# Low rank products of the q, k and v projections on 128 rows padded with zeros

### What is the reference?

```python
def _lora_proj(h, Wb, A, Bm, scale):          # rank R = 16, scale = 1/16
    return h @ Wb.T + h @ A.T @ Bm.T * scale

Q = _lora_proj(h, wq, qA, qB, lora_scale)     # h: normed x, 2048 wide
K = _lora_proj(h, wk, kA, kB, lora_scale)
V = _lora_proj(h, wv, vA, vB, lora_scale)     # 16 heads of 128
...
scores = jnp.einsum('bhqd,bhkd->bhqk', Q, K) / math.sqrt(DH)
```

### What does the change do?

The first operand of each low rank product is kept in full tiles of 128 rows that are zero except for its own 16 rows; q, k and v have a tile each (q has none for the first 512 rows). GpSimd clears `lb_s` and the eight tiles at the start, ahead of its first loads. Lines 568 and 584 then read all 128 rows of both operands. ScalarE makes two or three scalings of 16x512 for each s1 unit where it made one of 96x512. To make room, the ring of normed tiles has three places instead of four, and `diag` moves.

```diff
--- before.py
+++ after.py
@@ -219,6 +219,7 @@
         smax_s = sb("smax", [128, 8], F32)
         gring = sb("gring", [128, 1536], BF16)
         zspare = sb("zspare", [128, 1024], BF16)
+        s1x = sb("s1x", [128, 512], BF16)
         pU_t = es.enter_context(nc.psum_tensor("pU", [128, 1536], F32))
         pL_t = es.enter_context(nc.psum_tensor("pL", [128, 1024], F32))
         pM_t = es.enter_context(nc.psum_tensor("pM", [128, 512], F32))
@@ -255,7 +256,10 @@
                                                 sem("a_s1"), sem("a_rot"))
         a_vev, a_fw, a_exp, a_pt, a_ao = (sem("a_vev"), sem("a_fw"), sem("a_exp"), sem("a_pt"),
                                           sem("a_ao"))
+        a_s1p = sem("a_s1p")
         a_s1o, a_aff, a_g, a_zh = sem("a_s1o"), sem("a_aff"), sem("a_g"), sem("a_zh")
+
+        g_z = sem("g_z")
         block = es.enter_context(nc.Block())
 
 
@@ -294,7 +298,10 @@
         ostage = [at(b, 2048).bitcast(F32) for b in OSTAGE]
 
         lb_s = rx[:, 0:2048]
-        s1_s = rx[:, 2048:3584]
+
+        s1_k = [rx[:, 2048 + n * 512: 2560 + n * 512] for n in range(3)]
+        s1_v = [rx[:, 13824:14336], s1x, gring[:, 1024:1536]]
+        s1_q = [None, gring[:, 0:512], gring[:, 512:1024]]
 
         def rot_buf(n):
             return rx[:, 3584 + (n % 4) * 512: 4096 + (n % 4) * 512]
@@ -303,7 +310,7 @@
             return rx[:, 5632 + f * 128: 5760 + f * 128]
 
         def xn_buf(i):
-            return rx[:, 7680 + (i % 4) * 2048: 9728 + (i % 4) * 2048]
+            return rx[:, 7680 + (i % 3) * 2048: 9728 + (i % 3) * 2048]
 
         masks_s = rx[:, 7680:10880]
         ebuf = [rx[:, 10880:11520], rx[:, 11520:12160]]
@@ -316,7 +323,7 @@
         down_s = [rx[:, 4096 + t * 1024: 5120 + t * 1024].bitcast(F32) for t in range(8)]
         dtmp = [rx[:, 12288:13312].bitcast(F32), rx[:, 13312:14336].bitcast(F32)]
 
-        diag = [gring[:, q * 256:(q + 1) * 256].bitcast(F32) for q in range(4)]
+        diag = [zspare[:, q * 256:(q + 1) * 256].bitcast(F32) for q in range(4)]
 
         def gbuf(n):
             return gring[:, (n % 3) * 512:(n % 3) * 512 + 512]
@@ -484,6 +491,10 @@
 
 
         def prog_gpsimd(gp):
+            gp.memset(lb_s, 0.0).then_inc(g_z, 1)
+            for x in s1_k + s1_v + s1_q[1:]:
+                gp.memset(x, 0.0).then_inc(g_z, 1)
+            gp.wait_ge(g_z, 9)
             gp.dma_start(out=loraA_s, in_=loraA_d).then_inc(d_la, 16)
             gp.dma_start(out=loraO_s, in_=loraO_d).then_inc(d_la, 16)
             for n in range(3):
@@ -565,8 +576,9 @@
                         if half == 0:
                             t.wait_ge(d_lb, 48)
                             t.wait_ge(a_s1, chunk // 4 + 1)
-                        mm = t.matmul(dst, s1_s[64:80, chunk * 128:chunk * 128 + 128],
-                                      lb_s[64:80, g * 256:(g + 1) * 256], start=False, stop=True)
+                        c0 = chunk % 4 * 128
+                        mm = t.matmul(dst, s1_v[chunk // 4][:, c0:c0 + 128], lb_s[:, g * 256:(g + 1) * 256],
+                                      start=False, stop=True)
                         if half == 1:
                             mm.then_inc(t_un, 1)
                     return
@@ -579,9 +591,9 @@
                         continue
                     t.wait_ge(d_lb, 48)
                     t.wait_ge(a_s1, hc // 512 + 1)
-                    r = 0 if kind == "q" else 32
                     hd = 2 * g + a
-                    t.matmul(bank(bk), lb_s[r:r + 16, hd * 128:(hd + 1) * 128], s1_s[r:r + 16, hc:hc + 512],
+                    t.matmul(bank(bk), lb_s[:, hd * 128:(hd + 1) * 128],
+                             (s1_q if kind == "q" else s1_k)[hc // 512],
                              start=False, stop=True).then_inc(t_un, 1)
 
             def scores(i):
@@ -991,7 +1003,13 @@
                 n, bk = CNT[u], IDX[u] % 3
                 s.wait_ge(t_un, IDX[u] + 1)
                 if u[0] == "s1":
-                    s.mul(s1_s[0:96, u[2] * 512:(u[2] + 1) * 512], bank(bk)[0:96, :], 1.0 / 16.0).then_inc(a_s1, 1)
+                    s.wait_ge(g_z, 9)
+                    sg = u[2]
+                    if sg >= 1:
+                        s.mul(s1_q[sg][0:16, :], bank(bk)[0:16, :], 1.0 / 16.0).then_inc(a_s1p, 1)
+                    s.mul(s1_v[sg][64:80, :], bank(bk)[64:80, :], 1.0 / 16.0).then_inc(a_s1p, 1)
+                    s.wait_ge(a_s1p, (1, 3, 5)[sg])
+                    s.mul(s1_k[sg][32:48, :], bank(bk)[32:48, :], 1.0 / 16.0).then_inc(a_s1, 1)
                 elif u[0] == "v":
                     if n % 6 == 0 and u[1] >= 2:
                         s.wait_ge(t_av, 16 * (u[1] - 1))
@@ -1044,8 +1062,8 @@
                         s.activation(col(SD2, i - 3, 4), col(QQ, i - 3, 4), AF.Sqrt, bias=eps_rms).then_inc(a_sd2, 1)
                     s.wait_ge(v_nm, i + 1)
                     s.wait_ge(d_x[i % 3], 16 * (i // 3 + 1))
-                    if i >= 4:
-                        s.wait_ge(t_tr, i - 3)
+                    if i >= 3:
+                        s.wait_ge(t_tr, i - 2)
                     s.activation(xn_buf(i), xstage[i % 3], AF.Identity, bias=col(NMR, i),
                                  scale=col(RSTD, i)).then_inc(a_xn, 1)
                 for n in AFTER.get(i - 1, []):
```

### What does the profiler show before the change?

How to read it: one execution, slowest core, us unless ns; L and a number is a source line. 1 busy time by engine, 2 the same in 40 slices (tenths; PEclk the granted TensorE clock), 3 DMA queues, 4 the chain that set the end, 5 groups by cost and what they waited for, 6 DMA issues and landing times.

```text
span 2251.1 us, 32357 instructions; the slowest of 8 cores (2238.1 to 2251.1 us)
## 1 busy us (share of the span) xinstructions
PE 2154.9 (96%) x11672; PEld 1066.2 (47%) x11672; DVE 843.0 (37%) x1619; ACT 573.6 (25%) x939; POOL 71.8 (3%) x139
## 2 busy tenths in 40 slices
PE   2879999999999999999999999999999799999999
PEld 1535566556656533444444444444444344444444
DVE  6647774554454421112141214431422493010101
ACT  2545555555556500111111111111111100000000
POOL 0000000000000000000000000000000000000000
PEclk9999999999999989999999999999999899999999
DMA  8332243222123666333333333333333533636461
GB/s 223 103 68 42 39 119 65 44 38 41 37 53 86 147 172 146 74 75 75 75 75 75 75 75 75 75 76 75 76 75 75 111 77 84 140 90 136 92 137 52
DMA packets 40599, 195.29 MB, mean 87 GB/s; under 512 B 4800, under 2 KB 5312, under 8 KB 23296
## 3 DMA queue, kind: packets, MB, share of 16 engines
q0 software_dynamic: 18992, 134.95, 32.5%
q1 hardware_dynamic: 21456, 58.29, 7.9%
HBM read 307.18 MB, written 20.97 MB: 146 GB/s over the span
## 4 chain that ended last, share of the span: by engine, by line
PE 94%; DVE 2%; ACT 1%; issue 1%; DMA 1%; SPq 0%; DVEq 0%; ACTq 0%
PE pU L765 20%; PE pL L765 13%; PE pU L577 12%; PE pU L562 7%; PE pM L765 6%; PE pU L785 6%; PE pU L637 4%; PE pN L785 4%; PE pL L785 4%; PE pM L785 2%; PE pU L796 2%; PE pL L595 2%; PE pN L620 2%; PE pM L606 2%; PE pN L796 1%
## 5 line engine op out<-in xcount | busy, mean ns | idle before, releaser
L765 PE MATMUL pU<-rx,rw 128*128 128x512 bf16 x2064 | 457.8, 380 | 4.1 <-DMA rx<-x1scr 4.1
L765 PEld LDWEIGHTS pU<-rx,rw 128*128 128x128 bf16 x2064 | 202.2, 98 | 249.2 <-issue 7.1
L577 PE MATMUL pU<-big,rw 128*128 128x512 bf16 x1280 | 311.7, 379 | 0.0
L765 PE MATMUL pL<-rx,rw 128*128 128x512 bf16 x1360 | 303.8, 379 | 0.0
L964 DVE SCALAR_TENSOR_TENSOR big<-pU,wscup_su,gring 128x512 bf16<-128x512 f32 x86 | 64.6, 751 | 443.0 <-ACT gring L1092 425.9
L765 PEld LDWEIGHTS pL<-rx,rw 128*128 128x128 bf16 x1360 | 133.1, 98 | 160.5
L562 PE MATMUL pU<-rw,big 128*128 128x256 bf16 x1536 | 199.1, 274 | 0.0
L903 DVE CUSTOM_DVE_ANT_0 pL<-pL,rx 128x640 f32<-128x640 f32 x128 | 106.5, 832 | 172.4 <-PE pL L596 172.4
L577 PEld LDWEIGHTS pU<-big,rw 128*128 128x128 bf16 x1280 | 116.2, 98 | 109.8 <-issue 1.4
L785 PE MATMUL pU<-rw,big 128*128 128x512 bf16 x552 | 150.2, 381 | 16.1 <-DVE big L954 16.1
L562 PEld LDWEIGHTS pU<-rw,big 128*128 128x128 bf16 x1536 | 141.5, 98 | 25.6 <-issue 0.6
(11 more groups left out here) (161 smaller groups left out, 1956.0 us busy)
## 6 DMA issues: line engine op xcount, KB each, us to landing
rw<-wupT POOLq DMA_DIRECT2D x32, 1024.0 KB, 8.9
rw<-wgT POOLq DMA_DIRECT2D x32, 1024.0 KB, 10.4
rw<-wdT POOLq DMA_DIRECT2D x32, 1024.0 KB, 8.8
big<-xs SPq DMA_DIRECT2D x8, 1024.0 KB, 5.9
rw<-wkT POOLq DMA_DIRECT2D x8, 1024.0 KB, 8.4
rw<-wvT POOLq DMA_DIRECT2D x8, 1024.0 KB, 8.4
rw<-wqT POOLq DMA_DIRECT2D x8, 1024.0 KB, 8.5
big<-xs SPq DMA_DIRECT2D x16, 512.0 KB, 20.2
```

The lines of the kernel that those rows point to most:

```text
L577: t.matmul(bank(bk), wslot(s, f * 256 + a * 128, f * 256 + a * 128 + 128), h_tile(f, hc, 512), start=(f == 0), stop=False)
L765: mm = t.matmul(bank(r % 6), wslot(s, c0, c0 + 128), x1_tile(f, half * 512, 512), start=(f == 0), stop=(f == 15))
```

### How fast was the old version?

| quantity | value |
|---|---|
| median of 3 runs | 2255.42 us (2252.54 to 2400.53) |
| the profiled execution: its own time | 2252.64 us |
| the profiled execution: span of the slowest core | 2251.1 us (8 cores: 2238.1 to 2251.1) |
| TensorE (PE) busy | 2154.9 us, 96% |
| VectorE (DVE) busy | 843.0 us, 37% |
| ScalarE (ACT) busy | 573.6 us, 25% |
| GpSimd (POOL) busy | 71.8 us, 3% |
| share of PE in the chain that ended last | 94% |
| ScalarE's scaling of one s1 result, 96x512 (line 994) | 0.59 us |

### What did the forecast say?

The prediction took TensorE to bound the kernel where the change acts. From 2255 us it took 35 us for the gaps and added 2 us for the start-up, giving 2222 us, between 2212 and 2242.

### Did it help?

New time over old: 0.9899, so faster.

Compared fast for fast the ratio of the changed kernel to the one before is 0.9899, 95% interval [0.9864, 0.9935]; on a kernel of about 2254 us that is 23 us. In six of eight executions of the changed kernel and two of six of the one before, the cores of one die had a much lower clock; they are left out of the ratio, which so rests on two executions of the changed kernel. Those two took 2233.82 us (the profiled one) and 2225.85 us.

What follows compares the result with a forecast made beforehand.

Steps and rivals of the forecast that it cites:

- The reason given: At the closing low rank matmuls: TensorE loses about 0.10 us ahead of each 16-row matmul and 0.10 behind; 128 rows remove both.
- The pipe seems to drain when the number of rows in use changes: At the closing matmuls of q, k and v: switching between 128 and 16 rows causes both gaps, about 0.10 us each.
- The strongest rival: At the closing matmuls: gaps belong to source tile change and accumulation close; nothing won, about 2258 us; no chance of its own.
- 176 x 0.20 = 35 us: Over all 176 closing matmuls: both gaps go, saving 35 us, all on TensorE's path.
- the other engines have slack enough to follow: Attention stage: VectorE with 324 us and ScalarE with 320 us of work in 576 us can follow a faster TensorE.
- 2 us for nine clears on GpSimd and the extra scalings: Start-up: clears ahead of GpSimd's loads and extra ScalarE scalings of about 0.59 us cost 2 us in all.
- The milder case of the forecast: Denser matmuls lower the granted clock a little and part of the gain is given back, about 2235 us; no chance given.

### Why was the prediction right?

**The main cause.** The forecast was 2222 us, between 2212 and 2242; the ratio of 0.9899 [0.9864, 0.9935] puts the changed kernel near 2231 us. The reason given holds: in the kernel before, TensorE lost 0.10 us ahead of each 16-row matmul and 0.10 behind it, 176 times, and reading 128 rows takes both away. The attention stage, with 154 of them, went from 538.1 to 511.0 us on six of eight cores. With the closings alone put back to 16 rows it was 538.1 us again, and the kernel at 1.0014 times the one before.

**The mechanism.** "The pipe seems to drain when the number of rows in use changes" was an inference from two gaps. Two experiments bear out that the loss belongs to the change of rows: 64 rows cost the same (538.3 us on seven of eight cores), and a second 16-row matmul right behind the first cost only its own 0.11 or 0.21 us. That the time is a draining of the pipe no trace shows. The Trainium skill, "TensorEngine Tiling (Array Packing)", Key Properties, states that changing the tiling mode drains the engine and gives no time; if 16 or 64 rows count as another mode than 128, the traces agree and put a pair of switches at 0.20 us. The strongest rival, a gap of the change of source tile or of closing an accumulation, fell: separate tiles with 16 rows had the gap, the shared `lb_s` with 128 rows does not, and the accumulation closes at the same place in both.

**The size.** The prediction took 176 x 0.20 = 35 us, "all on TensorE's path, and the other engines have slack enough to follow". That slack was overrated. In the attention stage 154 x 0.20 = 30.8 us should have gone and 27.1 did. The steps between matmuls of core 3 account for it: those ahead of and behind the closings became 30.4 us shorter, those of the scores behind them and a few others 1.6 us more, and the waits of TensorE grew by 4.9 us. The list of waits shows only 3.0 of these, as waits for the exponential (0.7 us before, 3.7 after). A busy share of 56% over the stage hid that in some items three adds of 0.68 us stand ahead of the softmax's maximum on VectorE. With these adds cut small the stage took 507.8 us. The other 22 closings, in the start-up, gave 3.5 us where 4.4 were counted, judged by the kernel with 16-row closings.

**The start.** The prediction had added 2 us for nine clears on GpSimd and the extra scalings; it came to 0.3 us, and that was luck, for two effects not foreseen nearly cancel. The clears delayed GpSimd's loads, the last constant came about 5 us sooner, and the first transpose 4.3 us earlier; the same delay alone in the kernel before gave 3.9. From there to the first scores the changed kernel with its closings put back to 16 rows took 4.6 us longer than the one before. Of this 2.0 came with the delay alone; the extra scalings and a lower clock at that place are candidates for the rest, not separated.

**The clock.** The milder case of the forecast was that denser matmuls lower the clock, and about 2235 us come out. A lower clock did cost time, but that the density brings it isn't shown. In the profiled execution (2233.82 us) two cores ran near 0.8 of the clock from 87 to 248 us, which cost them 17 us each; they took 2227.7 and 2232.3 us and set the end. The slowest of the other six took 2222.1 us, against 2251.1 us for the slowest core of the kernel before. The second execution in the ratio took 2225.85 us. On four cores, against one before, the clock also fell to 1.2 GHz for 14 us in the output projection, which cost 6 us each; the slowest core before was the one that had this. It came on six cores, too, when the closings were put back to 16 rows and the matmuls were no denser than before, and on one when only the loads of the kernel before were delayed. Where the 32 low rank matmuls of that stretch were put on 128 rows too, it came on none of eight, and the kernel was at 0.9824 of the one before. But it came on none of eight either in the kernel before with each closing matmul of q, k and v issued twice, which kept those 32 at 16 rows. So what brings it stays open.

### What carries over to other kernels?

Read the price of a short matmul from the distance between starts, with its neighbours': a record of 384 ns looked like any other while the 16-row matmul of 512 columns cost 0.41 us instead of 0.22. Read waits that way too: the view of waits showed 3.0 of the 4.9 us that TensorE waited more. Where a small contraction stands among full ones, pad it to 128 rows with zeros, or put the small ones next to one another so that one pair of switches serves several (here shown for two in a row). Before counting such a gain in full, look at the items in which another engine is busiest, not at its mean over the stage.

### What was not expected of the hardware?

- Loads issued by GpSimd at 1.6 us held back the small constants on the other queue: `onesf`, issued at 4.3 us, was waited for until 15.4 us; with those loads at 7.2 us and it at 3.8, until 10.3 us.
- In the output projection the clock fell without any long wait: 0.93 us of waiting in a stretch in which every third matmul had 16 rows, on 18 of 56 cores in seven kernels. Without the gaps, and with the same wait, it stayed up on all eight cores of one kernel; one of the seven with the gaps had none either, so the gaps as its cause are not shown.
- Two cores of a die had a granted clock of 0.80 to 0.81 in the 110 us from 140 us on, while the other two cores of that die had 0.98 and 1.00 and core 0, on the other die, 0.98; the starts of 16 matmuls confirm it (4.38 us against 3.62).
